# A vision tower in one program: semaphores kept to the end, constants loaded a stage ahead, the experts' plan in the second attention's block

## The chip, the core and the metric

The kernel runs on 1 core of one Trainium2 chip. The metric is the device time of one execution in microseconds, as the median of several runs. The core has a matmul engine (PE, with its weight loads as PEld), a vector engine (DVE), an activation engine (ACT), a general engine (POOL) and a queue engine (SP) that issues transfers. Each runs its own list of instructions; they meet through semaphores.

## The reference

128 images of 2 x 104 x 104 go through four stages; the shapes below are those of the kernel.

- Patch stage: the image and four shifted copies, normalised over the whole of each image, scaled by a gamma and a beta, and convolved with 8 x 8 patches into 169 tokens of 128 features.
- First attention: layer norm, one projection for queries and keys, a hash bucket per token and head (signs against 5 hyperplanes), scores times 30 or, in the same bucket, 31, softmax, sum of values, residual.
- Second attention: layer norm, queries, keys and values of 8 heads, softmax, output projection, layer norm, then a gate of 8 experts.
- Experts: each token goes to the expert of its largest gate probability: 128 to 512 features, gelu, 512 to 128, times the probability, residual.

```python
h = tok(x)                                     # [128, 169, 128]
h = h + lsh_attention(layernorm(h))
n = layernorm(h)
t = layernorm(n + softmax(q k / 4) v Wo)       # q, k, v from n
p = softmax(t @ gate_W + gate_b); e = argmax(p)
h = h + (gelu(t @ W1[e] + b1[e]) @ W2[e] + b2[e]) * p[e]
```

## The kernel before, in words

`tower` (from L1912) calls the four stages in order: `patch_tokens`, `lsh_attention`, `ffn_attention`, `experts`. The tokens stay in one tile `hT` (features by tokens, 21632 columns). Each stage consists of blocks (`nc.Block()`). In a block every engine has a list of instructions; at its end each engine drains (the DRAIN rows of the trace), and all wait for each other before any starts the next block. So two blocks never overlap.

**Names and clears.** A stage makes its tiles and semaphores through `Names` (L88). They belong to the stage, and their places and numbers are given out again after it. So each of the first three stages ends with `n.clear()` (L99 to L105), a block of its own in which POOL sets each semaphore of the stage to zero, one instruction for each: 33 in the patch stage, 44 in the first attention, 61 in the second.

**Patch stage.** One block. SP loads rows of patches, 13 pairs of transfers, each after the row three before it is used up (`load`, L198). POOL adds the last correction to the tokens (L300); it is the stage's last work.

**First attention** (`lsh_attention`). Its first block loads seven constants on SP (L507), while DVE clears the paddings of tiles (L513 to L523) and then, when the constants have landed, sets a few columns (L526 to L531). The second block works on pairs of images, 64 of them, in a pipeline of steps written out one after the other: each engine has a function `step` with a fixed order of its parts, of which each belongs to another pair. On SP a step begins with the broadcast of the row maxima of the second image to all partitions (`keys_max`, L543 and twice L548), then stores the denominators (L568) once the outputs are copied out of PSUM by ACT (L796), reads them back in another layout (L573), stores the next maxima (`store_max`, L557), and later broadcasts these. POOL adds the broadcast maxima to the scores (`less_max`, L943), ACT takes the exponentials (L762).

**Second attention** (`ffn_attention`). Its first block loads 14 constants, seven on SP (L1061) and seven on ACT (L1067); DVE and POOL clear whole tiles (L1072, L1093); then DVE and PE fold weights into each other (L1077 to L1113): the bias of the output, the gate with the layer norm's gain, the output weights with the centring. The second block is a pipeline of steps like the first attention's. For each pair POOL scatters its 3 x 128 token rows of 258 numbers into a table in DRAM (`t_sorted`), sorted by expert, by an indirect transfer (L1640, 192 in all); DVE keeps the next free row of each expert in `run`. In step 42 SP loads the experts' second weights. At the end POOL waits until all scatters have landed.

**Experts.** The first block loads two constants again (L1711, L1712), writes a tile of zeros to spare rows of the table (L1714), scatters rows of zeros behind the last token of each expert (L1729, eight indirect transfers), and DVE works out the plan, a chain of 32 small instructions each waiting for the one before: for each of 176 slots of 128 tokens its expert and first row (L1747 to L1767). The second block goes through the slots: SP reads expert and row of a slot (L1777, L1778) and loads weights and token rows (L1780, L1783), PE multiplies (L1825, L1836), POOL scatters the results to the output (L1797).

## Time and profile before

| | |
|---|---|
| median of 3 runs | 3137.61 us (3135.54 to 3144.96) |
| the profiled execution | 3131.35 us |
| its span, first to last instruction | 3128.4 us |
| PE busy | 2688.4 us (86%) |
| DVE busy | 1980.6 us (63%) |
| POOL busy | 1713.2 us (55%) |
| ACT busy | 1614.7 us (52%) |
| main blocks of the stages, us from the start | patch 3 to 246, first attention 254 to 1423, second 1437 to 2639, experts 2667 to 3128 |

Times in the rows are microseconds from the first instruction. A row of the timeline gives the start, the length, the engine, the line of the kernel, the operation, what it writes and reads, how often, and in brackets how long the engine was idle before and what ended that. An engine's name with a q behind it means its list of instructions: what is issued there (a transfer, a clear, a drain) is not counted as busy time.

### The profile page before, as it was taken

Reading aid. Unit: us, or ns where it says so; the run is one execution under the profiler, and the core shown is the slowest. Engines: PE = TensorE matmul, PEld = TensorE weight load, DVE = VectorE, ACT = ScalarE, POOL = GpSimd, SP = SyncE. Lnnn points to the kernel's source line nnn. Section 1 sums busy time; section 2 is a strip of 40 time slices with the busy share of each in tenths; the row PEclk is TensorE's granted clock in tenths of the full one; section 3 lists DMA queues with packets and bytes.
Section 4 is the critical chain, followed back from the end, with each engine's and each line's share of the span. In section 5 each row is a group of like instructions: output and inputs, shape, how many; then the busy total and the mean of one; then the engine's idle time right before and its main releaser. Section 6 shows DMA issues by size and latency. Waiting matters only on the chain. (4 is left out here: it accounts for less than half of the span.)

```text
span 3128.4 us, 91707 instructions
## 1 busy us (share of the span) xinstructions
PE 2688.4 (86%) x33498; PEld 1775.4 (57%) x33499; DVE 1980.6 (63%) x3887; ACT 1614.7 (52%) x2641; POOL 1713.2 (55%) x2925
## 2 busy tenths in 40 slices
PE   4996888878788788865999999999999992799998
PEld 2553444444455454433566666666666662688887
DVE  6994777777767776752456666665666663555554
ACT  3553666666666666651555555555555540344443
POOL 5784677767676767661244444444444455333333
PEclk9996999999999999996999999999999995899999
DMA  6311545454544554540111111121211111555554
GB/s 270 127 69 57 147 141 152 146 148 144 151 149 144 146 150 146 149 142 23 29 51 56 57 56 58 55 59 53 93 55 59 56 56 53 169 182 182 182 182 147
DMA packets 218013, 351.29 MB, mean 112 GB/s; under 512 B 65456, under 2 KB 122928, under 8 KB 216496
## 3 DMA queue, kind: packets, MB, share of 16 engines
q1 hardware_dynamic: 200256, 296.83, 31.6%
q0 software_dynamic: 15232, 37.98, 3.4%
q10 hardware_dynamic: 2160, 11.45, 0.9%
q8 instruction: 249, 4.08, 0.6%
q14 instruction: 116, 0.95, 0.1%
HBM read 299.40 MB, written 46.57 MB: 111 GB/s over the span
## 5 line engine op out<-in xcount | busy, mean ns | idle before, releaser
L943 POOL TENSOR_TENSOR lsh_scr<-lsh_scr,lsh_nmb 128x507 f32<-128x507 f32 x512 | 583.6, 1173 | 278.0 <-DMA lsh_nmb<-maxima 274.3
L1465 DVE TENSOR_REDUCE att_nmx<-att_s 128x6 f32<-128x1014 f32 x256 | 310.8, 1214 | 271.8 <-PE att_s L1202 271.6
L762 ACT ACTIVATE lsh_scr<-lsh_scr 128x1014 f32<-128x1014 f32 x256 | 268.0, 1047 | 362.8 <-POOL lsh_scr L943 362.7
L1371 ACT ACTIVATE att_prob<-att_s 128x1014 f32<-128x1014 f32 x256 | 260.0, 1016 | 191.9 <-PE att_s L1202 190.7
L1640 POOL DMA_INDIRECT t_sorted<-att_rows,att_dest x192 | 190.1, 990 | 287.1 <-DVE att_dest L1568 244.9
L844 DVE SCALAR_TENSOR_TENSOR lsh_scr<-lsh_fac,lsh_s 128x2028 f32<-128x2028 bf16 x128 | 288.5, 2254 | 74.6 <-PE lsh_s L629 74.3
L1797 POOL DMA_INDIRECT out<-moe_ys,moe_ids x176 | 169.7, 964 | 287.6 <-DVE moe_ys L1899 282.9
L852 DVE TENSOR_REDUCE lsh_nm<-lsh_scr 128x12 f32<-128x2028 f32 x128 | 290.2, 2268 | 4.4
L778 ACT ACTIVATE lsh_fac<-lsh_s,lsh_col 128x2028 bf16<-128x2028 f32 x128 | 249.6, 1950 | 57.7 <-PE lsh_s L629 55.8
L1825 PE MATMUL moe_h<-moe_xt,moe_w 128*128 128x128 f32 x1408 | 240.9, 296 | 17.1 <-DVE moe_pre L1886 3.3
L231 PE MATMUL tok_pst<-tok_xg,tok_w 128*128 128x384 f32 (+1 forms) x520 | 195.6, 533 | 41.3 <-DMA tok_w<-in_wtok 29.2
L1197 PE MATMUL att_s<-att_kp,att_qp 32*128 32x169 f32 x2048 | 217.1, 329 | 8.0 <-ACT att_kp L1420 5.0
L1825 PEld LDWEIGHTS moe_h<-moe_xt,moe_w 128*128 128x128 f32 x1408 | 184.7, 191 | 61.9 <-issue 53.4
L1197 PE MATMUL att_s<-att_qp,att_kp 32*128 32x169 f32 x2048 | 215.8, 328 | 0.6 <-issue 0.5
L1886 DVE TENSOR_TENSOR moe_pre<-moe_h,hT 128x512 f32<-128x512 f32 x176 | 121.7, 692 | 134.8 <-PE moe_h L1825 128.3
L1861 ACT ACTIVATE moe_xt<-moe_x,moe_col 128x128 f32<-128x128 f32 x176 | 80.5, 457 | 242.9 <-PE moe_x L1817 241.8
L1836 PE MATMUL moe_y<-hT,moe_hid 128*128 x1408 | 195.7, 282 | 1.8 <-ACT moe_hid L1867 1.8
L1617 POOL TENSOR_TENSOR att_nwt<-att_rstd 128x16 f32<-128x16 f32 x213 | 45.8, 215 | 257.2 <-DVE att_rstd L1498 246.1
L1197 PEld LDWEIGHTS att_s<-att_kp,att_qp 32*128 32x128 f32 x2048 | 151.3, 185 | 50.0 <-issue 43.1
L231 PEld LDWEIGHTS tok_pst<-tok_xg,tok_w 128*128 128x128 f32 x520 | 97.8, 194 | 137.8 <-issue 71.2
L1836 PEld LDWEIGHTS moe_y<-hT,moe_hid 128*128 128x128 f32 x1408 | 170.6, 191 | 8.9 <-issue 2.6
L1197 PEld LDWEIGHTS att_s<-att_qp,att_kp 32*128 32x128 f32 x2048 | 150.0, 184 | 32.4 <-issue 28.5
(261 smaller groups left out, 6432.6 us busy)
## 6 DMA issues: line engine op xcount, KB each, us to landing
lsh_nmb<-maxima SPq DMA_DIRECT2D x128, 676.0 KB, 4.3
moe_w<-in_w SPq DMA_DIRECT2D x176, 256.0 KB, 3.0
lsh_nmb<-maxima SPq DMA_DIRECT2D x256, 169.0 KB, 4.7
moe_xs<-t_sorted SPq DMA_DIRECT2D x176, 129.0 KB, 2.8
att_rb<-reciprocals SPq DMA_DIRECT2D x64, 338.0 KB
tok_blk<-in_xblk SPq DMA_DIRECT2D x14, 896.0 KB, 4.6
hT<-in_ximg ACTq DMA_DIRECT2D x8, 1352.0 KB, 19.5
tok_pat<-in_xpatch SPq DMA_DIRECT2D x13, 832.0 KB, 6.2
```

The lines of the kernel that those rows point to most:

```text
L231: last = nc.tensor.matmul(acc, w_sb[:, s, :], xg[g % NX][:, s, 0:m * IMG], start=s == 0, stop=s == SRC - 1)
L762: fn(p[:, 2 * x:2 * x + 2, :], p[:, 2 * x:2 * x + 2, :], ACT.Exp, scale=scale).then_inc(sem("exp"), 1)
L778: fn(fac[:], ps_s[:, :, 0:3 * T], ACT.Relu, bias=col[:, 3:4], scale=2.0).then_inc(sem("fe"), 1)
L844: nc.vector.scalar_tensor_tensor(scr[s.mod(1, 2)][im][:], fac[:], 30.0, ps_s[:, :, 0:3 * T], ALU.add, ALU.mult).then_inc(sem("stt"), 1)
L852: nc.vector.tensor_reduce(nm[im][:, :, 0:4].rearrange("p x j -> p j x"), scr[s.mod(1, 2)][im][:, :, :].rearrange("p j (x t) -> p j x t", t ...
L943: nc.gpsimd.tensor_tensor(v, v, nmb[im][:, :, j, :], ALU.add).then_inc(sem("sub"), 1)
L1197: mm(ps_s[:, j, g * T:(g + 1) * T], w[at, g, im, 0:128], x[at, g, im, 0:T], start=True, stop=True)
L1371: fn(prob[im][:, j:j + 2, :], ps_s[:, j:j + 2, 0:3 * T], ACT.Exp, scale=scale).then_inc(sem("exp"), 1)
L1465: nc.vector.tensor_reduce(nmx[im][:, :, 32 * j + D:32 * j + D + 33:32].rearrange("p x j -> p j x"), ps_s[:, j:j + 2, 0:3 * T].rearrange("p ...
L1640: nc.gpsimd.indirect_dma_start(sorted_dram[:, :], bass.IndirectOffsetOnAxis(ap=dest[p][:, c:c + 1], axis=0), rows[p][:, c, :], None).then_ ...
L1825: last = nc.tensor.matmul(ps_h[p][:, f * 128:(f + 1) * 128], w1[k][:, f * 128:(f + 1) * 128], xt[p][:], start=True, stop=True)
L1836: last = nc.tensor.matmul(ps_y[p][:, 0:E], hid[p][:, f, :], w2_sb[:, bass.ds(e * (FC * E) + f * E, E)], start=f == 0, stop=f == FC - 1)
```

## The change

- Semaphores are made in a context that lasts to the program's end (`kept`), so nothing is cleared after the attentions. Those of the patch stage alone live until the first attention is over; their 33 clears are in POOL's list of the first attention's first block.
- The constants of the two attentions are tiles of the whole program. The seven of the first are loaded by SP in the patch stage, after the loads of row 6; the 14 of the second by SP in the first attention, one in each of the steps 32 to 45.
- In the second attention's first block only the paddings of tiles are cleared, not whole tiles, most of them between the folding of the gate and that of the output weights; the zero tile of the experts and three index fills (iota) are made there.
- The plan of the experts is worked out by DVE at the end of the second attention's second block, and the rows of zeros are scattered by POOL behind the last scatter of tokens. The experts' first block goes, with its two loads; the zeros for the spare rows are sent by SP in step 42 of the second attention.

```diff
-    def clear(self):
-
-        with self.nc.Block() as block:
-            @block.gpsimd
-            def _(pool):
-                for s in self.sems.values():
-                    pool.sem_clear(s)
...
+class SecondConstants:
...
+        self.loads = ((self.wq[:], a["att_wq"]), (self.wk[:], a["att_wk"]), (self.woT[:], a["att_woT"]),
...
 patch_tokens:
                 for i in range(2, GRID):
                     load(i)
+                    if i == GRID // 2:
+                        for dst, src in ready.loads:
+                            sp.dma_start(dst, src).then_inc(ready.loaded, 16)
...
-        n.clear()
+    return list(n.sems.values())
...
 lsh_attention:
-            @block.sync
-            def _(sp):
...
-                for dst, src in loads:
-                    sp.dma_start(dst[:], src).then_inc(sem("const"), 16)
-                sp.wait_ge(sem("const"), 16 * len(loads))
+            @block.gpsimd
+            def _(pool):
+                for s in done_with:
+                    pool.sem_clear(s)
...
-                dve.wait_ge(sem("const"), 16 * 7)
+                dve.wait_ge(fixed.loaded, 16 * len(fixed.loads))
...
                     if s.has(0):
                         keys_max(s, 0, 1)
+                    if 0 <= i - PAIRS // 2 < len(ready.loads):
+                        dst, src = ready.loads[i - PAIRS // 2]
+                        sp.dma_start(dst, src).then_inc(ready.loaded, 16)
                     if s.has(-1):
...
-        n.clear()
...
 ffn_attention:
-                for b in (*kp, *oh, *nmx):
+                for b in nmx:
                     nc.gpsimd.memset(b[:], 0.0)
+                for b in kp:
+                    nc.gpsimd.memset(b[:].rearrange("p g i t -> p (g i) t")[:, :, T:TP], 0.0)
+                for b in oh:
+                    nc.gpsimd.memset(b[:, :, T:TP], 0.0)
+                nc.gpsimd.iota(plan.lane_no[:], pattern=[[0, NE]], base=0, channel_multiplier=1,
...
-                cleared = (*xh, *qp, *vm, *vr, *hot)
-                for b in cleared:
-                    nc.vector.memset(b[:], 0.0).then_inc(sem("cleared"), 1)
-                dve.wait_ge(sem("const"), 16 * len(loads))
+                dve.wait_ge(fixed.loaded, 16 * len(fixed.loads))
...
                 nc.vector.tensor_tensor(c0[:], g0[:, NE:2 * NE], c0[:], ALU.add)
-                dve.wait_ge(sem("cleared"), len(cleared))
+                nc.vector.memset(plan.zeros[:], 0.0)
+                for b in xh:
+                    nc.vector.memset(b[:, :, T:TP], 0.0)
+                for b in qp:
+                    nc.vector.memset(b[:].rearrange("p g i t -> p (g i) t")[:, :, T:TP], 0.0)
+                for b in vm:
+                    nc.vector.memset(b[:].rearrange("p i h d -> p (i h) d")[:, :, D + 1:32], 0.0)
+                for b in vr:
+                    nc.vector.memset(b[:].rearrange("p i h d -> p (i h) d")[:, :, D + 1:32], 0.0)
+                for b in hot:
+                    nc.vector.memset(b[:], 0.0)
...
+                        sp.dma_start(sorted_dram[ZERO_ROW:ZERO_ROW + 128, :], plan.zeros[:]).then_inc(sem("none"), 16)
...
+                dve.wait_ge(sem("place"), PAIRS * DEST_OPS)
+                tt_(plan.after_last[:], run[:], plan.lane_no[:], ALU.add).then_inc(sem("tails"), 1)
+                link(tt_(plan.tot[:], run[:], lanes[:, 6, :], ALU.subtract))
...
                 steps(pool, LEAD, LAG, LOOP0, step)
+                pool.wait_ge(sem("tails"), 1)
+                hold(pool, sem("pass"))
+                for e in range(NE):
+                    nc.gpsimd.indirect_dma_start(
+                        sorted_dram[:, :], bass.IndirectOffsetOnAxis(ap=plan.after_last[:, e:e + 1], axis=0),
+                        plan.zeros[:], None).then_inc(sem("ended"), 16)
+                pool.wait_ge(sem("ended"), 16 * NE)
                 for p in range(3):
                     pool.wait_ge(sem(f"sent{p}"), 48 * len(range(p, PAIRS, 3)))
-        n.clear()
...
 tower:
+        first = FirstConstants(nc, ctx, a)
+        with ExitStack() as short:
+            used = patch_tokens(nc, short, first, hT, ident, a["ximg"], a["xblk"], a["xpatch"], a["gam"], a["bet"],
+                                a["wtok"], a["btok"])
+            second = SecondConstants(nc, ctx, a)
+            lsh_attention(nc, ctx, first, second, used, hT, ident, (den_dram, rec_dram, max_dram, std_dram))
+        plan = Plan(nc, ctx)
```

## Rows read from the trace of the kernel before

**Rows 1.** Busy time by stretch: length, busy (instructions) of each engine, PEclk, DMA, GB/s.

```profile
246.21:254.25 8.04, 0.00 (x1) 0.04 (x1) 2.90 (x23) 0.00 (x0) 0.00 (x0) 0.50 0.22 58
283.00:1400.00 1117.00, 902.07 (x12922) 541.29 (x12922) 796.29 (x935) 696.19 (x943) 788.98 (x1292) 0.95 0.49 147
1422.58:1437.03 14.45, 2.89 (x11) 2.42 (x11) 7.77 (x31) 0.00 (x0) 4.17 (x8) 0.50 0.25 66
2638.91:2672.07 33.16, 0.00 (x0) 0.00 (x0) 10.57 (x33) 0.00 (x0) 8.27 (x12) 0.50 0.16 54
```

**Rows 2.** Timeline, patch stage to first attention: start, us, instruction, [idle before <- releaser].

```profile
249.07 1.02 DVE L513 MEMSET lsh_vr<- 128x512 f32 x2 [6.80 <-PEq L101]
...
250.05 0.21 DVE L515 MEMSET lsh_xh<- 128x46 f32 x3
...
250.96 0.52 DVE L521 MEMSET lsh_vm<- 128x240 f32 x2
...
253.45 0.15 DVE L526 TENSOR_SCALAR lsh_below<-lsh_col 128x1 f32<-128x1 f32 x1 [1.92 <-DMA lsh_rest_one<-in_rest_one]
...
254.25 0.90 PE L687 MATMUL lsh_g<-hT,lsh_mean_w 128*128 128x338 f32 x1 [12.57 <-PEq L501]
```

**Rows 3.** Line 105, the clears of the whole program: duration ns min/median/max, first and last start.

```profile
L105 POOLq EVENT_SEMAPHORE_RANGE_CLEAR  x138: 37/38/47, 246.5 to 2652.1; - x138
```

**Rows 4.** Timeline, first to second attention.

```profile
1432.77 0.19 DVE L1095 CAST att_upper<-att_bwide 128x128 bf16<-128x128 f32 x1
...
1436.28 0.44 DVE L1113 COPY att_woc<-att_g 128x272 f32<-128x272 f32 x1 [1.21 <-PE att_g L1083]
...
1437.03 0.90 PE L1246 MATMUL att_g<-hT,att_mean_w 128*128 128x338 f32 x1 [0.78 <-PEq L1051]
```

**Rows 5.** Timeline, second attention to experts.

```profile
2637.95 0.96 POOL L1640 DMA_INDIRECT t_sorted<-att_rows,att_dest  x1 [0.30 <-issue]
...
2652.61 0.27 DVE L1745 MEMSET moe_zeros<- 128x258 f32 x1 [18.69 <-PEq L101]
...
2654.01 0.98 POOL L1729 DMA_INDIRECT t_sorted<-moe_zeros,moe_after_last  x1 [1.06 <-DVE moe_after_last L1747]
...
2662.99 0.97 POOL L1729 DMA_INDIRECT t_sorted<-moe_zeros,moe_after_last  x1 [0.30 <-issue]
...
2666.36 0.24 DVE L1767 TENSOR_SCALAR moe_tile_row<-moe_first_row 1x176 int32<-1x176 f32 x1
```

**Rows 6.** Lines 1115 and 1708, the ends of their blocks: POOL's DRAIN, duration ns.

```profile
L1115 POOLq DRAIN  x1: 6930/6930/6930, 2640.8 to 2640.8; - x1
...
L1708 POOLq DRAIN  x1: 709/709/709, 2666.0 to 2666.0; - x1
```

**Rows 7.** Timeline of SP's queue in the patch stage, two pairs of loads.

```profile
105.50 0.43 SPq L206 DMA_DIRECT2D tok_pat<-in_xpatch  x1
119.83 0.33 SPq L205 DMA_DIRECT2D tok_blk<-in_xblk  x1
```

**Rows 8.** Waits of POOL, 860 to 1090: us in total, times, longest.

```profile
POOL lsh_scr L943 <- DMA lsh_nmb<-maxima: 51.6, 17, 5.1
```

**Rows 9.** Waits of SP's queue, 860 to 1090.

```profile
SPq L85 <- ACT lsh_osb L796: 4.1, 6, 1.0
```

**Rows 10.** Timeline of SP's queue in the first attention, from two steps.

```profile
875.41 1.11 SPq L548 DMA_DIRECT2D lsh_nmb<-maxima  x2
877.50 0.53 SPq L568 DMA_DIRECT2D denominators<-lsh_osb  x1
...
892.63 1.12 SPq L548 DMA_DIRECT2D lsh_nmb<-maxima  x2
893.97 0.53 SPq L568 DMA_DIRECT2D denominators<-lsh_osb  x1
```

**Rows 11.** DMA issues from 246 to 1437: count, KB each, us to landing.

```profile
lsh_nmb<-maxima SPq DMA_DIRECT2D x128, 676.0 KB, 4.3
...
lsh_wq<-in_lsh_wq SPq DMA_DIRECT2D x1, 128.0 KB, 2.1
```

More of the change, by code:

```diff
@@ L111, in ps, with __init__ @@
         return self.ctx.enter_context(self.nc.psum_tensor(f"{self.stage}_{name}", shape, dt))
[L115 removed]
+class FirstConstants:
+    def __init__(self, nc, ctx, a):
+        n = Names(nc, ctx, "lshc", ctx)
+        self.wq, self.sel = n.sb("wq", [128, 2, 128]), n.sb("sel", [128, 2, E])
+        self.wv, self.hyp = n.sb("wv", [128, E]), n.sb("hyp", [128, 128])
+        self.col, self.mean_w = n.sb("col", [128, 8]), n.sb("mean_w", [128, 128])
+        self.rest_one = n.sb("rest_one", [128, 2, 4])
+        self.loaded = n.sem("loaded")
+        self.loads = ((self.wq[:], a["lsh_wq"]), (self.sel[:], a["lsh_sel"]), (self.wv[:], a["lsh_wv"]),
+                      (self.hyp[:], a["lsh_hyp"]), (self.col[:], a["lsh_cols"]), (self.mean_w[:], a["mean_w"]),
+                      (self.rest_one[:], a["rest_one"]))
@@ new lines, with __init__ @@
+class Plan:
+    def __init__(self, nc, ctx):
+        n = Names(nc, ctx, "plan", ctx)
+        self.zeros, self.lane_no = n.sb("zeros", [128, ROW]), n.sb("lane_no", [128, NE])
+        self.after_last = n.sb("after_last", [128, NE], U32)
+        self.tot, self.tiles_of, self.ends, self.jump = (
+            n.sb(x, [128, NE]) for x in ("tot", "tiles_of", "ends", "jump"))
+        self.tot_i = n.sb("tot_i", [128, NE], I32)
+        self.slot_no, self.dump = n.sb("slot_no", [1, SLOTS]), n.sb("dump", [128, BODY])
+        self.which = [n.sb(f"which{p}", [1, SLOTS]) for p in range(2)]
+        self.first_row = [n.sb(f"first_row{p}", [1, SLOTS]) for p in range(2)]
+        self.tile_expert, self.tile_row = (n.sb(x, [1, SLOTS], I32) for x in ("tile_expert", "tile_row"))
@@ L972, in _, with ffn_attention @@
                 steps(pool, LEAD, LAG, LOOP0, step)
-        n.clear()
-def ffn_attention(nc, hT, ident, a, drams, sorted_dram, run, weights):
+def ffn_attention(nc, kept, fixed, plan, hT, ident, drams, sorted_dram, run, weights):
     scale = 0.25
@@ L1676, in tiles, with experts @@
         step(s, s % BODY, s // BODY)
-def experts(nc, ident, sorted_dram, out, run, lanes_in, cols_in, w1_dram, weights):
+def experts(nc, kept, plan, col, ident, sorted_dram, out, w1_dram, weights):
     FC = FF // 128
@@ L1685, in experts @@
     with ExitStack() as ctx:
-        n = Names(nc, ctx, "moe")
+        n = Names(nc, ctx, "moe", kept)
         sem = n.sem
-        lanes, col = n.sb("lanes", [128, 10, NE]), n.sb("col", [128, 8])
-        zeros, lane_no = n.sb("zeros", [128, ROW]), n.sb("lane_no", [128, NE])
-        after_last = n.sb("after_last", [128, NE], U32)
-        tot, tiles_of, ends, jump = (n.sb(x, [128, NE]) for x in ("tot", "tiles_of", "ends", "jump"))
-        tot_i = n.sb("tot_i", [128, NE], I32)
-        slot_no = n.sb("slot_no", [1, SLOTS])
-        which = [n.sb(f"which{p}", [1, SLOTS]) for p in range(2)]
-        first_row = [n.sb(f"first_row{p}", [1, SLOTS]) for p in range(2)]
-        tile_expert, tile_row = n.sb("tile_expert", [1, SLOTS], I32), n.sb("tile_row", [1, SLOTS], I32)
+        tile_expert, tile_row, dump = plan.tile_expert, plan.tile_row, plan.dump
         w1 = [n.sb(f"w1{p}", [128, FF]) for p in range(BODY)]
-        dump = n.sb("dump", [128, BODY])
         xs = [n.sb(f"xs{p}", [128, ROW]) for p in range(BODY)]
@@ L1931, in _ @@
                 sp.wait_ge(ld, 16)
-        patch_tokens(nc, hT, ident, a["ximg"], a["xblk"], a["xpatch"], a["gam"], a["bet"], a["wtok"], a["btok"])
-        lsh_attention(nc, hT, ident, a, (den_dram, rec_dram, max_dram, std_dram))
-        ffn_attention(nc, hT, ident, a, (den_dram, rec_dram, std_dram), sorted_dram, run,
+        first = FirstConstants(nc, ctx, a)
[5 more added lines that the diff above has]
+        plan = Plan(nc, ctx)
+        ffn_attention(nc, ctx, second, plan, hT, ident, (den_dram, rec_dram, std_dram), sorted_dram, run,
                       list(zip(weights, (a["w2"], a["b1"], a["b2"]))))
-        experts(nc, ident, sorted_dram, out, run, a["lanes"], a["att_cols"], a["w1"], weights)
+        experts(nc, ctx, plan, second.col, ident, sorted_dram, out, a["w1"], weights)
 def constants():
```

151 lines of the change are left out of this document (58 added, 93 removed).

## The prediction, on record before the result

> **What bounds the kernel now.** I read first the busy time by stretch, to see where no engine does much. The program is four stages one after the other, and between two of them every engine waits for all others. In the three stretches of [rows 1] that lie between stages the matmul engine is as good as idle: 8.04 us from the last work of the patch stage to the first matmul of the first attention, 14.45 us to that of the second attention, 33.16 us to that of the experts; 55.7 us in all. The change works there. Inside the stages it adds a few transfers, and the one stage that is sensitive to them is the first attention, of which 1117 us stand in the same view: no engine is full (902 us of matmul, 796 of DVE, 789 of POOL), so a chain of waits bounds it, which I come to below.
>
> Then the timelines of the three stretches, to see what is late last in each. At the first, POOL's last work ends at 246.21, and DVE's first memset starts at 249.07 and has waited for an instruction of the clearing block (L101) [rows 2]; the clears are 138 instructions on POOL's queue [rows 3], 33, 44 and 61 by the names of the three stages. DVE's memsets are done at 251.53 (253.45 less the 1.92 of idle), then it waits for the last constant; from there 0.80 us pass to the first matmul. At the second stretch the constants are there at 1432.77, and the folding of the weights from then to 1436.72 is a chain between DVE and PE; a change of block without clears takes 0.31 us (1436.72 to 1437.03) [rows 4]. At the third, POOL issues its last scatter at 2637.95 [rows 5] and then stands 6.93 us in a DRAIN [rows 6]; the clears, the zero rows (eight scatters, 2654.01 to 2662.99) and the experts' plan on DVE (2652.61 to 2666.60) follow, and only then the experts' main block begins, 0.31 after the plan, at 2666.9.
>
> **The change, part by part.**
>
> First stretch. The clearing block goes; its 33 clears move to POOL's queue beside DVE's memsets. They took at most 2.86 less two changes of block, 2.2 us, and DVE needs 2.46 + 0.80 beside them: covered; without that cover they would cost 2.2. The constants are loaded in the patch stage. First matmul: 246.21 + 0.31 + 2.46 + 0.80 = 249.8, against 254.25: **4.5 us** gained. The seven loads stand in SP's queue behind the loads of row 6; at about 0.43 us each they take 3 us, and SP has nothing else to issue from the end of that pair at 105.93 to row 7 at 119.83 [rows 7], so 11 us of cover are left.
>
> Second stretch. No clears at all, and the constants are long loaded (the last of the 14 is issued in step 45 of 64, so the wait for them can't bind). What stays on DVE: three small memsets, 0.3 us (estimate, from 0.27 for the 258 columns of the zero tile [rows 5]), the folding chain of 3.95 us (1432.77 to 1436.72), and now inside it the clearing of paddings and of the zero tile. I price that by DVE's own memsets [rows 2]: 0.07 for each of six 46-column paddings, about 0.11 for three of 92, 0.52 for the pair of 240, half of that for the smaller pair, 0.27 for the zeros, 0.1 for the counters: 1.9 us. Before, DVE stood 1.21 us at that place waiting for PE [rows 4], so 0.7 us shows. POOL's shortened memsets and three index fills stay below DVE's time. First matmul: 1422.58 + 0.31 + 0.3 + 3.95 + 0.7 + 0.31 = 1428.15, against 1437.03: **8.9 us**.
>
> Third stretch. The zero scatters follow the last row scatter directly: first at 2639.2, spacing 1.28 us (eight from 2654.01 to 2662.99), last at 2648.2. From the last scatter to the DRAIN 3.0 us passed (2662.99 to 2666.0), then the DRAIN. It took 6.93 us after 192 scatters and 0.71 after 8 [rows 6], that is 34 ns each and 0.44 fixed; for 200 together I estimate 7.2. 2648.2 + 3.0 + 7.2 + 0.31 = 2658.7, against 2666.9: **8.2 us**. How the DRAIN grows is the unknown here: its ends are 6.9 and 7.7 (the two added). The plan is at most 14.0 us of DVE (2652.61 to 2666.60); begun as late as 2637.95 it would end at 2651.9, under the DRAIN. The transfer of zeros to the spare rows is one issue more on SP in step 42 of the second attention, behind three weight loads that stand there already, with nothing but the block's end waiting for it.
>
> Here a page speaks against the change. The row first: the first and the last of eight zero scatters, beside the plan's DVE instructions, took 0.98 and 0.97 us, and the last row scatter, beside which DVE stood idle (18.69 us), 0.96 [rows 5]. The Trainium skill (SBUF — State Buffer, section SBUF: two separate sides) says that GpSimd cannot write the descriptors of its transfers while VectorE holds the shared port, and that a transfer of 620 ns then took 3100. By that page the move puts the plan beside row scatters too, and the sum would lose what the rival on it gives; the trace does not agree so far.
>
> First attention, what the change costs. In each of steps 32 to 45 SP issues one load of the 14, behind the broadcast of the maxima (L548) and ahead of the store of the denominators (L568). Behind that store stand on SP its read-back, the store of the next maxima (L557) and their broadcast (L543, L548), and for this POOL waits: 51.6 us in 17 waits in 860 to 1090, where these steps lie [rows 8]. So a delay of L568 goes through to the step. In six of the 14 steps SP waited there for the outputs' copy, 4.1 us in all [rows 9], 0.7 each, more than one issue: hidden. 877.50 is such a step, 0.98 after the broadcast's end; 893.97 is not, 0.22 [rows 10]. In the other eight the issue of 0.43 shows: 3.4 us. The bytes: 918 KB in 14 loads, 66 KB each. 676 KB landed in 4.3 us at the median and 128 KB in 2.1 [rows 11], 2.2 us for 548 KB, so 0.26 us for 66; in eight steps 2.1 us. Together **5.5 us** lost. The ends: nothing, if the loop takes it up elsewhere, and 14 x 0.43 + 918 KB at the stage's 147 GB/s [rows 1] = 6.0 + 6.2 = 12.2. I take 5.5, as the slack of these very steps is in the rows. A gain is excluded: an issue more brings no wait forward.
>
> The Trainium skill (DMA: Bandwidth & Descriptors, section Queues, rings and completion order) says that descriptors are consumed in ring order on each transfer engine. By that the store stands behind all bytes ahead of it, and the loss would be nearer 12.2 than 5.5; no row shows yet which.
>
> Sum: 4.5 + 8.9 + 8.2 - 5.5 = 16.1 us. The profiled execution took 3131.35 us (span 3128.4), so 3115.2 of its own kind; it lies 6.3 below the median of the three runs, 3137.61, which were 3135.54 to 3144.96. The forecast is for the median: 3137.6 - 16.1 = 3121.5.
>
> **The rivals.**
>
> The loads are hidden: the loop has slack of its own, and the loss is nothing. Gain 21.6, 3116 us. For it: two steps differ in that gap by 0.76 us already (0.98 and 0.22); against it: eight steps without slack. 0.20.
>
> The loads cost their upper end: 21.6 - 12.2 = 9.4 us gained, 3128 us, within what a measurement of this kernel can tell from no change, about 0.3% or 9.4 us. For it: the store shares its queue with 1 MB of broadcasts. 0.13.
>
> Slower: one load ahead of the store puts a whole landing, 2.1 us [rows 11], on the chain of each step, not its bytes. 14 x (0.43 + 2.1) = 35.4 us lost in the first attention, 13.8 net, 3151 us. It decides from 21.6 / 14 = 1.54 us per step. For it: a broadcast lands in 4.3 us at the median, so the queue is deep; against it: stores and broadcasts follow each other there today without adding up so. 0.03.
>
> DVE holds POOL off its scatters in the third stretch. What can be new against before is the plan beside the last three or four row scatters, at most their 4 us again: gain 12.1, 3125.5 us. Against it: the durations of the zero scatters. 0.03. It is what the first page above would do here.
>
> That the change does nothing can't be: the clears and the two waits for constants stand in the rows and have no cover.
>
> **How the numbers follow.** Forecast 0.61, time 3121.5. Its own bounds: the DRAIN 0.3 less or 0.5 more, the block starts 1 us in all, the loss 0 to 12.2, gains of 8 to 23, and some 3 us between the runs. The range 3111 to 3131 takes in the forecast, the hidden loads, their upper end and the port; it leaves out the slower case and odd runs. Faster by over 0.3% (below 3128.2): 0.61 + 0.20 + 0.03 = 0.84; within 0.3%: 0.13; slower: 0.03.
>
> **What would show it.** Right: no clears between blocks; about 3.6 us from the last POOL work of the patch stage to the first matmul of the first attention, 5.6 to that of the second; eight zero scatters at 1.28 us right behind the last row scatter, then one DRAIN of about 7.2 and no second; the first attention longer by about 5.5 us, all in steps 32 to 45, as longer waits of POOL for the maxima. Wrong: a DRAIN of over 8 us, memsets that stretch beside POOL's, a patch stage that grows, or steps 32 to 45 longer by over 1 us each.

## The result and the profile after

The changed kernel took 3114.3 us (median of 7, 3101.1 to 3117.2), the kernel before, on the same chip, 3133.4 (median of 7, 3126.3 to 3145.0). The ratio is 0.9922, 95% interval 0.9905 to 0.9939: 24 us faster, 19 to 30 (the two medians alone lie 19.1 us apart here, and 27.1 in the repeat below, whose ratio is the same). The forecast was 16.1 us faster. 3114.3 lies in its range, but against the time of before on the same chip the gain is half as large again as forecast. The profiled execution of the changed kernel took 3115.41 us, its span 3112.2.

Busy time by stretch, the three stretches and a piece of the first attention of the same length, as in [rows 1]:

```profile
247.62:251.23 3.61, 0.00 (x0) 0.03 (x1) 2.77 (x23) 0.00 (x0) 0.00 (x0) 0.50 0.00 0
281.00:1398.00 1117.00, 912.21 (x12906) 546.07 (x12905) 796.18 (x935) 695.90 (x939) 790.45 (x1292) 0.94 0.50 148
1415.76:1421.17 5.41, 2.86 (x11) 2.42 (x11) 3.63 (x32) 0.00 (x0) 2.00 (x11) 0.50 0.00 0
2629.46:2654.33 24.87, 0.00 (x1) 0.01 (x1) 5.58 (x16) 0.00 (x0) 7.75 (x9) 0.50 0.19 65
```

The stretches went from 8.04 to 3.61, from 14.45 to 5.41 and from 33.16 to 24.87 us: 4.4, 9.0 and 8.3 gained, where 4.5, 8.9 and 8.2 were forecast. DVE's work in the first is much the same as before (2.90 and 2.77 us), and what went there is waiting; in the second it fell from 7.77 to 3.63 us, as whole tiles are no longer cleared.

The timeline of the first two stretches (start, length, engine, line, operation, idle time before and its releaser):

```profile
248.10 1.03 DVE L551 MEMSET lsh_vr<- 128x512 f32 x2 [4.45 <-PEq L236]
...
250.46 0.14 DVE L564 TENSOR_SCALAR lsh_below<-lshc_col 128x1 f32<-128x1 f32 x1
...
251.23 1.46 PE L728 MATMUL lsh_g<-hT,lshc_mean_w 128*128 128x338 f32 x2 [8.18 <-PEq L542]
...
1414.98 0.78 POOL L1000 TENSOR_TENSOR hT<-hT,lsh_att 128x338 f32<-128x338 f32 x1 [6.68 <-DVE lsh_att L944]
...
1416.31 0.26 DVE L1121 CAST att_upper<-attc_bwide 128x128 bf16<-128x128 f32 x1
...
1418.67 0.27 DVE L1133 MEMSET plan_zeros<- 128x258 f32 x1
...
1420.43 0.43 DVE L1149 COPY att_woc<-att_g 128x272 f32<-128x272 f32 x1
...
1421.17 0.91 PE L1284 MATMUL att_g<-hT,attc_mean_w 128*128 128x338 f32 x1 [1.24 <-PEq L1087]
```

The row at 250.46 is the one that waited 1.92 us for a constant [rows 2]; it has no wait now. The cast with which the folding of the weights begins [rows 4] comes 0.55 us behind POOL's last work. The clearing of the paddings (1418.67 to 1420.4) stands where DVE used to wait for PE.

What this cast waited for before is in two more rows of the kernel before:

```profile
1431.95 0.58 PE L1077 MATMUL att_g<-att_col,att_wo 128*128 128x1 f32 x2 [17.78 <-DMA att_bwide<-in_prefix_w]
...
1432.74 0.12 DVE L1093 MEMSET att_hot<- 128x28 uint32 x2
```

The last constant had landed at 1431.95, when PE went on. DVE was still clearing whole tiles, without a pause, and came to the cast at 1432.77. So the landing and the clearing ran side by side there, and the clearing ended last, by 0.8 us.

The timeline from the second attention to the experts, and the DRAINs of POOL at the ends of the second attention's and the experts' block:

```profile
2628.50 0.97 POOL L1709 DMA_INDIRECT t_sorted<-att_rows,att_dest  x1 [0.30 <-issue]
...
2629.77 0.97 POOL L1735 DMA_INDIRECT t_sorted<-plan_zeros,plan_after_last  x1 [0.30 <-issue]
...
2635.32 0.24 DVE L1674 TENSOR_SCALAR plan_tile_row<-plan_first_row 1x176 int32<-1x176 f32 x1
...
2638.68 0.96 POOL L1735 DMA_INDIRECT t_sorted<-plan_zeros,plan_after_last  x1 [0.30 <-issue]
...
2650.90 0.38 SPq L1785 DMA_DIRECT2D moe_w<-in_w  x1
```

```profile
L1151 POOLq DRAIN  x1: 7588/7588/7588, 2641.5 to 2641.5; - x1
...
L1778 POOLq DRAIN  x1: 5445/5445/5445, 3106.3 to 3106.3; - x1
```

The eight zero scatters follow the row scatters 1.27 us apart, the plan ends 6 us ahead of the DRAIN's start, and one DRAIN of 7.59 is left between the stages (7.2 forecast, 7.7 its upper end).

In the first attention, the waits of SP's queue and of POOL in the steps with loads, which answer to [rows 9] and [rows 8]:

```profile
SPq L581 <- DMA maxima<-lsh_nmT: 45.3, 13, 4.2
SPq L85 <- DMA denominators<-lsh_osb: 37.7, 13, 3.6
SPq L85 <- DVE lsh_nmT L902: 9.5, 12, 1.6
```

```profile
POOL lsh_scr L984 <- DMA lsh_nmb<-maxima: 53.7, 15, 5.9
```

Two rows of the same view of the kernel before, beside the one in [rows 9]:

```profile
SPq L85 <- DVE lsh_nmT L861: 13.7, 14, 2.0
...
SPq L85 <- POOL lsh_rstd L952: 1.9, 4, 0.8
```

SP's 4.1 us of waiting for the outputs' copy is gone, and so is its wait for POOL's deviations; the one for the row maxima is 9.5 instead of 13.7 (it stood at 9.3 in a second profile of before). POOL waits 2.1 us more. SP's queue in one such step, from the same trace:

```profile
872.35 1.11 SPq L586 DMA_DIRECT2D lsh_nmb<-maxima  x2
873.50 0.59 SPq L603 DMA_DIRECT2D attc_wk<-in_att_wk  x1
874.20 0.53 SPq L609 DMA_DIRECT2D denominators<-lsh_osb  x1
```

A load holds the store behind it 0.70 us, not the 0.43 that I put in.

### The profile page after: what moved, and what is told of

It reads as the page before. It is cut to its first block and busy times, and to the rows that moved or that the text cites. A ratio compares the mean times of both kernels' runs of the same rounds, so it can differ in the third digit from the quotient of the medians.

```text
span 3112.2 us, 91554 instructions
## 1 busy us (share of the span) xinstructions
PE 2704.9 (87%) x33498; PEld 1784.9 (57%) x33499; DVE 1978.3 (64%) x3887; ACT 1616.4 (52%) x2641; POOL 1710.1 (55%) x2925
## 5 line engine op out<-in xcount | busy, mean ns | idle before, releaser
L819 ACT ACTIVATE lsh_fac<-lsh_s,lshc_col 128x2028 bf16<-128x2028 f32 x128 | 249.8, 1951 | 64.0 <-PE lsh_s L670 62.2
L1866 ACT ACTIVATE moe_xt<-moe_x,attc_col 128x128 f32<-128x128 f32 x176 | 80.5, 458 | 235.4 <-PE moe_x L1822 235.4
```

Of the source, the lines that this page charges most:

```text
L819: fn(fac[:], ps_s[:, :, 0:3 * T], ACT.Relu, bias=col[:, 3:4], scale=2.0).then_inc(sem("fe"), 1)
```

## The experiments

My theory after the result: the stretches came as forecast, and the 14 loads cost less than 5.5 us. The rival: they cost what was forecast, and something else gained more. Later two more questions came up: what TensorE's clock makes of the shorter stretches, and where a rest of some 6 us lies. "Us to before" is the ratio times about 3130 us, with its interval.

| kernel | ratio to before (95%) | us to before |
|---|---|---|
| changed kernel again | 0.9922 (0.9899 to 0.9945) | -24 |
| e1 loads early | 0.9914 (0.9891 to 0.9938) | -27 |
| e2 a load in each step | 0.9935 (0.9914 to 0.9957) | -20 |
| e3 three loads more | 0.9953 (0.9935 to 0.9971) | -15 |
| before again | 0.9997 (0.9986 to 1.0008) | -1 |
| e4 no drain | 0.9868 (0.9852 to 0.9884) | -41 |
| e5 clears back | 0.9959 (0.9945 to 0.9973) | -13 |
| e6 constants in the block | 0.9919 (0.9903 to 0.9935) | -25 |
| e7 before with 64 loads | 1.0049 (1.0029 to 1.0069) | +15 |
| e8 PE kept busy | 0.9934 (0.9917 to 0.9952) | -21 |
| e9 drains in the loop | 0.9907 (0.9890 to 0.9925) | -29 |
| e10 no drain, loads early | 0.9877 (0.9858 to 0.9897) | -38 |
| e11 before, padded | 0.9979 (0.9963 to 0.9994) | -7 |
| e12 PE busy, sized | 0.9910 (0.9886 to 0.9933) | -28 |
| e13 all three | 0.9855 (0.9830 to 0.9880) | -45 |
| e14 before, no clears | 0.9964 (0.9946 to 0.9982) | -11 |
| e15 half the pad | 0.9989 (0.9973 to 1.0005) | -3 |
| e16 padded again | 0.9990 (0.9976 to 1.0004) | -3 |

**The price of the loads.** The changed kernel itself, then without loads in the first attention (e1), with one more in each step that had none (e2), and with three more beside each of the 14 (e3).

> The changed kernel itself, once more, in more rounds. The forecast's sum with its loss of 5.5 us gives a gain of 16.1 us against the kernel before; the rival without any loss (loads hidden) 21.6 us. The three stretches between stages should again be shorter by 4.4, 9.0 and 8.3 us (26.0 us from the last matmul of the second attention to the block of the experts). Steps 32 to 45 of the first attention: 17.9 us each by the forecast (17.49 before and 0.39), 17.5 by the rival.

```diff
 e1, patch stage, behind the pair of row 6
-for dst, src in ready.loads:
-    sp.dma_start(dst, src).then_inc(ready.loaded, 16)
+for c in (ready, later):
+    for dst, src in c.loads:
+        sp.dma_start(dst, src).then_inc(c.loaded, 16)
 ...
 first attention, SP's step
-if 0 <= i - PAIRS // 2 < len(ready.loads):
-    dst, src = ready.loads[i - PAIRS // 2]
-    sp.dma_start(dst, src).then_inc(ready.loaded, 16)
 ...
```

> The 14 constants of the second attention are loaded in the patch stage, behind the first attention's seven, so SP issues none in the first attention. Forecast's theory (the 14 loads cost 5.5 us there): the first attention 5.5 us shorter than in the changed kernel, the total too. Rival (hidden): the total as the changed kernel, within 3 us. Both: the patch stage no longer than 1 us more, as SP has some 11 us without work there and 21 issues take 9.

```diff
 e2, first attention, SP's step
+elif s.has(0):
+    sp.dma_start(spare[i % 2][:], mean_dram).then_inc(sem("spare"), 16)
 ...
+sp.wait_ge(sem("spare"), 16 * 50)
```

> A load of 64 KB (the mean matrix, into a tile that nothing reads) at the same place of SP's queue in each of the 50 steps that had none. Forecast's theory: 0.39 us per load (0.43 of issue in 8 steps of 14, 0.15 of bytes), so 20 us more in the first attention than in the changed kernel. Rival (hidden): within 3 us of it. The slower rival (a whole landing per load, 2.5 us): 126 us more. The other stages as they were.

```diff
 e3, behind each of the 14
+for b in spare:
+    sp.dma_start(b[:], mean_dram).then_inc(sem("spare"), 16)
 ...
+sp.wait_ge(sem("spare"), 16 * 42)
```

> Three loads of 64 KB more behind each of the 14, into tiles that nothing reads. SP is held 1.3 us longer in each of steps 32 to 45. Forecast's theory: the slack of 0.7 us is then used up in all steps, so issue and bytes show, 42 x (0.43 + 0.26) = 29 us in these 14 steps, 2.1 us each. Rival (hidden, with a slack as large as the largest wait of SP there): under 0.3 us a step, 4 us in all. If the slack lies between 0.4 and 1.7 us, something between: the size tells how much a step can take.

The changed kernel came out as the first time, and its steps 32 to 45 take 17.6 us each in both profiles, against 17.5 and 17.3 in the two of before. e1 is 3 us below it with intervals of 7: it doesn't tell 0 from 5.5. What it shows is the slack. SP's waits in the same 14 steps, without loads:

```profile
SPq L85 <- DVE lsh_nmT L900: 12.4, 12, 2.5
SPq L85 <- ACT lsh_osb L835: 6.2, 9, 1.6
SPq L85 <- POOL lsh_rstd L991: 2.8, 4, 1.4
```

In the second profile of before the three are 9.3, 3.3 and 1.2. With the loads the last two are gone: 3.3 to 6.2 us of waiting at the store, where I had looked, and 1.2 to 2.8 further on in the step, where I had not. The wait for the row maxima, 9.3 to 13.7 without loads and 9.5 with them, shows no clear fall. e2 is 4 us above the changed kernel for 50 loads, 0.08 us each, where the forecast has 20; e3 is 10 us above it for 42, 0.23 us each, where the forecast has 29. Both are far under the forecast, but the differences are as large as the intervals, and e2's alone could be nothing. So I put the same loads into the kernel before, with more copies.

```diff
 e7, kernel before, SP's step of the first attention
     keys_max(s, 0, 1)
+    sp.dma_start(spare[i % 2][:], a["mean_w"]).then_inc(sem("spare"), 16)
 ...
+sp.wait_ge(sem("spare"), 16 * PAIRS)
```

> The kernel before, with one load of 64 KB (the mean matrix, into a tile that nothing reads) at the forecast's place of SP's queue in each of the first attention's 64 steps; nothing else of the change. Forecast's price, 0.39 us per load: 25 us slower than before. Hidden loads: within 3 us of before. The price that the second kernel with added loads (50 loads, 5 us) would give, 0.1 us each: 6 us slower; the price that its steps in the profile gave, 0.26 us each: 17 us slower.

15 us for 64 loads (9 to 22): 0.24 us each, 0.14 to 0.34. The forecast's 25 us and the hidden loads' 3 lie both outside. Fourteen such loads cost 3.3 us, 2.0 to 4.7, if each costs the same (two spare tiles also move the working tiles by 1 KB, of which below). The stores of the denominators, one in each step, show it too; their first and last start in e7, and in a second profile of the kernel before:

```profile
L570 SPq DMA_DIRECT2D denominators<-lsh_osb x64: 518/528/558, 317.6 to 1417.1; - x64
```

```profile
L568 SPq DMA_DIRECT2D denominators<-lsh_osb x64: 519/528/557, 320.0 to 1407.1; - x64
```

63 steps take 1099.5 us against 1087.1. A single profile is not enough for it, though: the first one of before has 1091.3. The profiles of all kernels give the price a second time, from the loads themselves: by the starts of the same stores, steps 32 to 45 take 244.8 to 246.6 us (mean 245.5) in the seven profiles with just the 14 loads there, and 239.3 to 245.4 (mean 242.6) in the ten without a load. That is 2.9 us, near e7's 3.3 and under the forecast's 5.5.

**What each part gains.** The clears alone back in (e5), the second constants alone back in their block (e6), and the clears alone out of the kernel before (e14).

```diff
 e5, at the end of the first three stages
+n.clear()
 ...
```

> The clearing of semaphores goes back into a block of its own after each of the first three stages, all else as in the changed kernel. By the rows of before: 2.4 us more in the first stretch (2.9 from POOL's last work to DVE's first memset, against 0.5), 2.8 in the second (3.4 against 0.55), 4.2 in the third (61 clears between the drain and the next block): 9.4 us of the 21.7 gained between stages. Rival: the clears were hidden behind POOL's drain or DVE's memsets, then under 3 us in all, and the rest of the change made the gain.

```diff
 e6, first block of the second attention, none in the first attention
+for dst, src in fixed.loads[0::2]:
+    sp.dma_start(dst, src).then_inc(fixed.loaded, 16)
 ...
+for dst, src in fixed.loads[1::2]:
+    nc.scalar.dma_start(dst, src).then_inc(fixed.loaded, 16)
 ...
```

> The 14 constants of the second attention are loaded in its own first block, on two queues as before; none in the first attention. Forecast's theory: the stretch before the second attention grows by the landing, 6.8 us from the first issue to the last constant, less 0.4: 6.4 us more; the first attention loses its 5.5 us: net 1 us slower than the changed kernel. If the loads in the first attention cost nothing: 6.4 us slower. If they cost 0.27 us each (the first runs' steps): 3.8 us less there, 2.6 us slower in all.

```diff
 e14, kernel before, at the end of the first three stages; semaphores kept
-n.clear()
 ...
```

> The kernel before with its semaphores kept and without the clears between stages (the first stage's clears stand beside DVE's memsets, as in the changed kernel); loads, memsets, plan and zero rows as before. By the undone kernel's rows: 2.4, 3.0 and 4.2 us less in the three stretches, 9.6 us below before. If the changed kernel's gain beyond its stretches (some 6 us more than the stretches and loads make) hangs on the clears or on the semaphores, 15 to 17 us below before.

The three stretches of e5, by busy time (the third from the second attention's last matmul to the experts' first, 31.05 in the changed kernel):

```profile
246.56:252.55 5.99, 0.00 (x0) 0.02 (x1) 2.77 (x23) 0.00 (x0) 0.00 (x1) 0.50 0.00 0
1415.82:1424.23 8.41, 2.85 (x11) 2.41 (x11) 3.62 (x32) 0.00 (x0) 2.00 (x10) 0.50 0.00 1
2619.62:2654.84 35.22, 0.00 (x1) 0.01 (x1) 11.05 (x38) 0.00 (x0) 12.65 (x13) 0.50 0.19 64
```

They are 2.4, 3.0 and 4.2 us longer, 9.6 together against 9.4 expected; the total is 11 us longer. So the clears had no cover, and they make 9.6 of the 21.7 us. In e14 the stretches are 5.70, 11.37 and 33.97 (8.04, 14.45 and 39.3 or 38.7 in the two profiles of before, the third counted as here), some 10 us less, and the total 11 less (6 to 17). In e6 the second stretch is 10.67 instead of 5.41, 5.3 us of the constants' landing, while the total is the changed kernel's: loading ahead gains 5.3 us at the boundary and gives 3.3 of it back in the loop, a net that these intervals don't resolve. The 9.0 us of the second stretch are thus 3.0 for the clears of semaphores, 5.3 for the loads and 0.7 for the shorter clearing of tiles (e14's 11.37 against e6's 10.67). The 5.3 need the shorter clearing too: by the rows of before, DVE's clearing of whole tiles ended 0.8 us behind the last landing, so with it the loads ahead would by these rows have gained nothing there (not run).

**The drain.** The row of 7.59 us is the longest single row left between the stages. e4 ends the two last main blocks without it: each transfer of GpSimd already has a semaphore that the block waits for. e9 puts drains into the loop instead.

```diff
 e4, second attention's main block and the experts' block
-with nc.Block() as block:
+with nc.Block(no_gpsimd_drain=True) as block:
```

> The main block of the second attention and the block of the experts end without GpSimd's drain; every transfer of GpSimd is still waited for by its semaphore. If the drains are bookkeeping that nothing needs, 7.6 us go between second attention and experts (26.0 to 18.4 us from the last matmul to the experts' block) and 5.4 at the program's end: 13.0 us less than the changed kernel, some 3097 us. Rival: the drain waits for transfers that are still under way, and whatever follows waits as long: 0 to 2 us less. Third case: only the one between the stages is on the path, 7.6 us less.

```diff
 e9, second attention, POOL's step
 if s.has(-6):
+    if s.i % 8 == 0:
+        pool.drain()
     scatter(s)
```

> The changed kernel with a drain of GpSimd ahead of the row scatters in every eighth step of the second attention, where POOL waits 5 us for the destinations. If the drain's time grows with the transfers issued since the last one (34 ns each and 0.44 fixed, from 6.93 for 192 and 0.71 for 8), each in the loop takes 1.3 us and is hidden, and the one at the end, behind 26 scatters, takes 1.3 instead of 7.6: 6 us less. If it grows with all transfers of the program, the last stays at 7.6 and the total too. If it waits for the landing of transfers alone, those in the loop take under 0.5 us.

Busy time from the second attention's last matmul to the experts' first, and from the experts' last matmul to the end, of the changed kernel and of e4:

```profile
2623.28:2654.33 31.05, 0.00 (x1) 0.01 (x1) 11.03 (x38) 0.00 (x0) 12.61 (x13) 0.50 0.22 73
3102.11:3112.20 10.09, 0.00 (x0) 0.00 (x0) 0.65 (x2) 0.00 (x0) 1.61 (x2) 0.70 0.04 13
```

```profile
2612.34:2635.39 23.05, 0.00 (x0) 0.00 (x0) 11.05 (x38) 0.00 (x0) 12.64 (x13) 0.50 0.28 98
3082.53:3086.80 4.27, 0.00 (x0) 0.00 (x0) 0.65 (x2) 0.00 (x0) 1.45 (x2) 0.67 0.09 31
```

8.0 and 5.8 us less, 13.8 where 13.0 were expected; by the times, e4 is 17 us below the changed kernel. Nothing took the drain's place. In e9, the drains in the loop and the one at the block's end (duration ns min/median/max):

```profile
L1731 POOLq DRAIN  x8: 2235/3676/3687, 1596.6 to 2566.6; - x8
```

```profile
L1151 POOLq DRAIN  x1: 2167/2167/2167, 2627.0 to 2627.0; - x1
```

The last took 2.17 us behind 26 scatters instead of 7.59 behind 200, and the stretch 25.2 instead of 31.05; the total is 5 us below the changed kernel's. So the last drain's cost goes with the transfers since the drain before it, not with all of the program's. Those in the loop took 3.68 behind 24, three times what I expected.

**The clock.** In the first profiles the second attention was 6 to 8 us longer than before in most, without any edit to PE's work there. The granted clock from its first matmul on, in stretches of 35, 18 and 47 us, in the kernel before and the changed one (the sixth figure, behind POOL's, is PEclk; 0.50 is the lower of the two levels, 1.2 GHz):

```profile
1437.03:1472.03 35.00, 22.77 (x69) 11.55 (x70) 6.82 (x20) 6.44 (x14) 6.38 (x30) 0.50 0.04 10
1472.03:1490.03 18.00, 15.71 (x200) 9.09 (x198) 8.35 (x13) 7.42 (x13) 4.14 (x19) 0.98 0.05 12
1490.03:1537.03 47.00, 43.11 (x696) 27.23 (x696) 22.19 (x38) 24.59 (x40) 9.76 (x38) 1.00 0.13 30
```

```profile
1421.17:1456.17 35.00, 22.84 (x70) 11.55 (x70) 6.83 (x20) 6.45 (x14) 6.46 (x30) 0.50 0.05 10
1456.17:1474.17 18.00, 16.64 (x110) 9.73 (x113) 5.51 (x7) 3.68 (x6) 1.44 (x7) 0.50 0.04 11
1474.17:1521.17 47.00, 42.78 (x701) 26.21 (x702) 22.28 (x39) 24.52 (x40) 9.52 (x37) 0.99 0.10 22
```

The level fell while PE stood idle between the attentions. In the one it comes back after 35 us, in the other after 53, with 200 against 110 matmul instructions in the 18 us between. Two kernels keep PE at work through the gap with matmuls that nobody reads.

```diff
 e8, tail of the first attention, first block and first steps of the second
+def idle(n):
+    pe.wait_ge(sem("stt"), 2 * PAIRS)
+    pe.wait_ge(sem("fe"), 2 * PAIRS)
+    for _ in range(n):
+        mm(ps_s[:, 0, 0:256], ident[:], sel[:].rearrange("p g e -> p (g e)"), start=True, stop=True)
 ...
+if s.i >= PAIRS:
+    idle(8)
 ...
 steps(pe, LEAD, LAG, LOOP0, step)
+idle(12)
 ...
+if s.i < -1:
+    idle(4)
```

> The changed kernel with matmuls that nobody reads (256 columns each, into a bank of PSUM that is free there): 28 in the tail of the first attention, 8 in the first block of the second, 12 in each of its first three steps. If the granted clock falls because TensorE stands idle between the two attentions, and its late return costs 7 us in the second attention's start (53 us at the low level in the first 100 us, against 35 in some executions), the low level lasts under 20 us there and the total is 7 to 15 us below the changed kernel's. If the clock's return has nothing to do with what TensorE does there, or if the start is a chain of waits on other engines, the total is the changed kernel's, within 3 us, or a few us more for matmuls in the way.

The tail holds 36 of them; the 28 there is a miscount.

e12 is the same with 6 and 1 in the place of 8 and 12, 19 in the tail.

> The changed kernel with the unread matmuls again, but only 19 in the tail of the first attention, so that they end before POOL's last work does and the second attention's first matmul comes as early as in the changed kernel (5.4 us behind POOL, not 11.3). If the clock's late return costs 7 us in the start of the second attention, the total is 6 to 9 us below the changed kernel's in most executions (ratio to before some 0.990). If the clock is worth nothing there, the changed kernel's total (0.992).

In e8 the unread matmuls ended 5.7 us behind POOL's work and held the block's end: the stretch was 11.3 us, not 5.4, and the total 4 us above the changed kernel, within the interval. In e12 the stretch is 5.7. The same three pieces of its second attention:

```profile
1416.91:1451.91 35.00, 30.93 (x160) 22.85 (x160) 7.06 (x21) 7.00 (x15) 7.46 (x34) 0.95 0.05 11
1451.91:1469.91 18.00, 15.35 (x221) 9.68 (x220) 8.51 (x15) 7.25 (x13) 3.14 (x15) 1.00 0.08 18
1469.91:1516.91 47.00, 43.46 (x700) 27.52 (x707) 22.73 (x39) 24.79 (x40) 11.19 (x38) 1.00 0.11 29
```

From its first matmul to its last the second attention takes 1192.8 us in e8 and e12 and 1193.0 in e13; it takes 1194.6 to 1197.3 where the clock comes back after some 35 us, and 1201.9 to 1205.7 where it comes back after 53 or more. So the late return costs 7 us and more, and work in the gap prevents it; in the total of e12 it shows as 4 us, within the interval. The return is late in five of the eight profiles of the changed kernel's kind with the stretch of 5.4, in e6, and also in e15 and e16, two of the six with the long stretch of before: either kernel can draw it, and I can't say that the shorter stretch makes it likelier. It is no likely source of the changed kernel's gain, as in these profiles it was late on that side more often, not less.

**The rest.** The stretches gained 21.4 us with the program's end (10.09 us there against 9.77), the loads took 3.3; that makes 18, and 24 were measured (19 to 30). Some of the rest lies in the first attention. From its first matmul to POOL's last work it took 1168.3 us in the first profile of before and 1164.5 in that of the changed kernel, 1161.9 and 1156.1 in the second ones: 3.8 and 5.8 us shorter, in spite of the loads. Part of it is the start. The stores of the denominators in the first profiles of before and of the changed kernel, and the granted clock from 18.5 to 27.4 us after the first matmul in the same two:

```profile
L568 SPq DMA_DIRECT2D denominators<-lsh_osb x64: 518/528/638, 319.4 to 1410.6; - x64
```

```profile
L609 SPq DMA_DIRECT2D denominators<-lsh_osb x64: 519/528/558, 312.7 to 1405.1; - x64
```

```profile
272.75:281.65 8.90, 7.64 (x28) 3.80 (x28) 2.79 (x10) 2.97 (x4) 3.30 (x16) 0.50 0.14 40
```

```profile
269.73:278.63 8.90, 7.08 (x73) 4.12 (x74) 3.44 (x11) 4.57 (x8) 3.16 (x14) 1.00 0.11 26
```

From the first matmul (254.25 and 251.23) to the first store there are 65.1 us before and 61.5 after, and the clock is back 9 us earlier. The second run of before was to show whether that is chance: its clock is back after 27.8 us again, its start takes 64.3. Of the twelve profiles with the first stretch of 3.6 us, ten have the clock back 17.4 to 18.5 us after the first matmul and starts of 61.0 to 63.3 us; e3 and e8, with the same instructions up to there, have it back after 27 and starts of 64.0 and 65.1. The eight with a longer stretch (5.7 to 8.2 us) have it back after 22.2 to 29.0 us and starts of 62.7 to 65.2. So the earlier return is worth 2 us between the means (62.3 and 64.2), and it goes with the shorter stretch, though not always.

Another candidate is the place of the tiles. The first attention's tiles lie 7.4 KB further on in the changed kernel, as the second constants stand ahead of them. e11 and e16 put an unused tile of that size into the kernel before, e15 half of it.

```diff
 e11, e16 (e15: 924), first attention of the kernel before
+pad = n.sb("pad", [128, 1848])
 below = n.sb("below", [128, 1])
```

> The kernel before with an unused tile of 7.4 KB per partition ahead of the first attention's working tiles, so that these lie at the addresses that they have in the changed kernel. In the profiles so far the first attention's 63 steps take 1089 us in the kernel before, and 1080 to 1086 in three of the four profiles of the changed kernel's kind with 14 loads. If the place of the tiles makes that, this kernel is 5 to 9 us faster than before; if not, the same within 2.5 us.

> The kernel before with an unused tile of half the size, 3.7 KB per partition, ahead of the first attention's working tiles. If where a tile lies makes the 6.6 us of the padded kernel (2 to 12), another place gives another time, between 8 us below and 8 us above before; if it was chance, the same as before within 3 us, and the repeat of the padded kernel too.

> The padded kernel (7.4 KB) once more. If the place makes the difference, again 4 to 9 us below before, and the first attention's 63 steps at 1075 to 1082 us in the profile. If the first result was chance, within 3 us of before, and the steps at 1085 to 1092 us.

First 6.6 us faster (2 to 12), then 3.1 (1 slower to 8 faster), and 3.4 with half the pad (2 slower to 8 faster). The two of the same kernel don't exclude each other, nor nothing at all for the second. Their first attentions, by the first and the last store of the denominators:

```profile
L569 SPq DMA_DIRECT2D denominators<-lsh_osb x64: 518/528/557, 317.1 to 1391.9; - x64
```

```profile
L569 SPq DMA_DIRECT2D denominators<-lsh_osb x64: 519/528/557, 319.2 to 1400.4; - x64
```

1074.8 and 1081.2 us for one and the same kernel; e14, without a pad and without loads, has 1077.8. So the place of the tiles isn't shown to be the cause. Much of the difference sits in steps that no edit touches: the 31 steps ahead of the loads take 530 to 544 us in the profiles without added loads there, 540.9 and 543.2 in the two of before, 543.7 and 535.4 in the two of the changed kernel.

**All together.** No drain, the constants loaded in the patch stage (e10), and with them the sized unread matmuls (e13).

> The changed kernel without GpSimd's drain at the end of the two last main blocks, and with the second attention's constants loaded in the patch stage. 13 us less than the changed kernel by the drains, and 0 to 5.5 us more by the loads that leave the first attention: 14 to 18 us below the changed kernel, the fastest so far.

> No drain of GpSimd at the end of the two last main blocks, constants loaded in the patch stage, and the unread matmuls in the sized form. If the three add up: 13 us, 0 to 3 us and 6 to 9 us below the changed kernel, ratio to before some 0.984 to 0.986. If the matmuls are worth nothing, as without them (0.987).

e10 is 38 us faster than before (32 to 44), e4's 41 within the interval, so the early loads add nothing that shows. e13 is 45 us faster than before (37 to 53), 21 beyond the changed kernel, and the fastest of all.

## Why the prediction was right and where it was wrong

**The stretches, right in size.** 4.4, 9.0 and 8.3 us against 4.5, 8.9 and 8.2: the clears without cover (e5: 9.6 us), the constants loaded ahead (e6: 5.3), the plan and zero rows in DVE's and POOL's free time. Two readings behind these numbers were off. In the second stretch the prediction has the constants there at 1432.77 and the wait for them without cover; they were there at 1431.95, and DVE's clearing of whole tiles covered the wait. The sum came out because the change shortens that clearing as well. In the third the DRAIN is 0.4 longer than estimated, as the eight zero scatters added 0.66 us and not 34 ns each, and the wait ahead of it 0.2 shorter.

**The first attention, the step that failed.** The step "First attention, what the change costs" has the stage longer by 5.5 us, with a gain excluded. In the two pairs of profiles it came out 3.8 and 5.8 us shorter. Two things in the step were wrong. First, the price of the loads: e7 says 3.3 us (2.0 to 4.7) and the steps themselves 2.9. They do cost time, and POOL waits longer for the maxima, as the prediction has it. The issue was priced too low, 0.43 for 0.70 us of SP's time, but the slack was counted only at the store of the denominators; SP waits for the deviations further on in the same step, and that wait is gone from the changed kernel's profile too (1.2 to 2.8 us in three without loads). Whether this is all that makes the price smaller isn't shown. That the loads would be hidden was the rival with 0.20; its total came nearest, its reason is excluded by e7. The upper end and a whole landing per load (2.5 us each) are excluded as well.

**What the sum left out.** Second, "A gain is excluded" spoke of the loads alone and left out that the clock comes back earlier in this stage behind a shorter stretch, worth 2 us. With 3.3 in the place of 5.5 the sum gives 18 us, with the 2 us some 20, inside the interval of 19 to 30. Some 4 us to the measured 24 stay open: steps without any edit differ by more than that from one profile to the next, and the place of the tiles gave 3 to 7 us, which its repeat alone can't tell from nothing. The clock in the second attention, 7 us and more, is no likely cause, as in these profiles its late return fell more often on the changed kernel. That the first two profiled spans differ by 16.2 us (3128.4 and 3112.2), just the forecast, is luck: this late return stands in the second of them, 6.4 us.

**The scatters and the order of the ring.** The zero scatters beside the plan took 0.96 to 0.97 us each, those without it the same. The Trainium skill (SBUF — State Buffer, section SBUF: two separate sides) has GpSimd locked out of writing descriptors while VectorE runs an operation in a mode that takes the shared ports. No such wait shows in these rows, and the rival with its 3% is out; whether the plan's small instructions run in such a mode, no row shows. The added loads cost 0.24 us each, bytes and issue together. The Trainium skill (DMA: Bandwidth & Descriptors, section Queues, rings and completion order) has descriptors consumed in ring order; by that I had put the loss nearer 12.2 than 5.5 us, and e7's 3.3 doesn't agree with this use of it.

## What to carry to other kernels

Between stages, where every engine waits for all others, each instruction and landing counts in full and can be added up from the rows, here to 0.2 us; in a loop bound by waits, count the slack along the whole queue behind an added instruction and not at the next wait alone, and measure the price with many copies of it. Where a wait and other work end close together, read which of them ends last: shortening the one alone gains little. Look at what the end of a block does by itself: two drains here cost 13.8 us, more than the largest of the three gains, and every transfer behind them was already waited for by its semaphore. Where stages differ by 7 us that no edit touched, look at when the clock comes back after the gap before you seek a cause in the edit.

## What was not expected

- GpSimd's drain took 0.71 us behind 8 transfers [rows 6], 2.17 behind 26, 6.93 behind 192 and 7.59 behind 200 at the end of a block, but 2.24 behind 6 and 3.68 behind 24 inside the loop: neither one price for each transfer nor one constant.
- The clock came back 17 to 29 us after the first matmul of the first attention, and 34 to 55 us after that of the second's main block where PE stood idle ahead of it. With PE kept at work through the gap the mean of the first 35 us of the second attention was 0.95, not 0.50.
- One and the same kernel had first attentions of 1074.8 and 1081.2 us (63 steps), with transfers of the same size and number.
